# A four-layer graph network on one core: the last normalisation taken group by group with its squares on ScalarE, the neighbour weights applied before the counts, and the first chunk of counts put between the groups

**Profiler page.** How to read it: one execution, slowest core, us unless ns; L and a number is a source line. 1 busy time by engine, 2 the same in 40 slices (tenths; PEclk the granted TensorE clock), 3 DMA queues, 4 the chain that set the end, 5 groups by cost and what they waited for, 6 DMA issues and landing times.

```text
span 3922.1 us, 37110 instructions
## 1 busy us (share of the span) xinstructions
PE 2203.3 (56%) x11497; PEld 1368.2 (35%) x11497; DVE 1745.8 (45%) x2706; ACT 981.7 (25%) x1791; POOL 1607.2 (41%) x1664
## 2 busy tenths in 40 slices
PE   3111111111113666678989677777777777777389
PEld 2000000000001132454544455555555555555245
DVE  6121112111126223343423367666666666766742
ACT  0000000000001322200110145555555555555311
POOL 2766666666670000002000455555555555555300
PEclk7555555555555778878999788888888888888689
DMA  9999200000003978763358577777887777777443
GB/s 389 368 333 366 90 1 2 1 1 2 1 6 137 403 297 325 266 190 96 109 188 259 163 209 215 215 218 212 221 225 211 211 218 213 217 213 217 130 134 113
DMA packets 509104, 724.18 MB, mean 185 GB/s; under 512 B 70756, under 2 KB 366621, under 8 KB 509008
## 3 DMA queue, kind: packets, MB, share of 16 engines
q1 hardware_dynamic: 437444, 608.72, 47.2%
q0 software_dynamic: 65680, 109.05, 10.9%
q10 hardware_dynamic: 5884, 5.21, 0.4%
HBM read 402.27 MB, written 320.51 MB: 184 GB/s over the span
## 4 chain that ended last, share of the span: by engine, by line
PE 36%; another core or an unknown queue 28%; DVE 12%; issue 9%; DMA 8%; ACT 7%; SPq 0%; ACTq 0%; POOL 0%; DVEq 0%; POOLq 0%
PE PS L677 8%; DMA G<-adj_d 7%; PE PS L981 5%; PE PS L951 4%; PE PS L960 4%; PE PS L976 3%; PE PS L1006 2%; DVE V L1648 2%; PE PS L811 2%; PE PS L975 1%; DVE V L1649 1%; ACT OSF L1266 1%; ACT M L1259 1%; ACT D L1277 1%
## 5 line engine op out<-in xcount | busy, mean ns | idle before, releaser
L595 POOL DMA_INDIRECT G<-tab_sv,src_e x784 | 768.3, 980 | 648.7 <-PE PS L677 395.5
L605 POOL DMA_INDIRECT adj_d<-D,place x782 | 752.9, 963 | 410.3 <-issue 240.7
L733 PE MATMUL PS<-G,V 128*128 128x4 bf16 x391 | 41.8, 171 | 885.3 <-issue 488.5
L981 PE MATMUL PS<-M,ident 128*128 128x512 f32 x392 | 272.7, 785 | 334.3 <-ACT M L1259 247.4
L733 PEld LDWEIGHTS PS<-G,V 128*128 128x128 bf16 x391 | 33.6, 104 | 973.0 <-issue 529.2
L1656 DVE TENSOR_REDUCE D<-PS 128x8 f32<-128x24 f32 x98 | 17.5, 178 | 714.7 <-remote 710.8
L1955 DVE TENSOR_TENSOR_SCAN RB<-mring,RB,PS 128x512 f32<-128x512 bf16 x196 | 250.3, 1277 | 139.3 <-PE PS L981 132.6
L1935 DVE TENSOR_TENSOR_SCAN HTx<-PS,HTx,D 128x512 f32<-128x512 f32 x196 | 250.9, 1280 | 90.7 <-remote 49.2
L976 PE MATMUL PS<-VT 128*128 128x128 f32 x1568 | 287.1, 285 | 0.0
L595 POOL DMA_INDIRECT wlast<-wsum_d,last_i x25 | 23.9, 957 | 627.7 <-DVE last_i L1867 620.4
L1266 ACT ACTIVATE OSF<-PS 128x512 f32<-128x512 f32 x392 | 212.3, 593 | 269.9 <-PE PS L677 160.6
(11 more groups left out here) (402 smaller groups left out, 4694.3 us busy)
## 6 DMA issues: line engine op xcount, KB each, us to landing
frac_d<-OSF SPq DMA_DIRECT2D x196, 512.0 KB
adj_d<-RB SPq DMA_DIRECT2D x7, 12800.0 KB, 44.0
G<-adj_d SPq DMA_DIRECT2D x161, 512.0 KB, 6.1
run_d<-RB SPq DMA_DIRECT2D x4, 12992.0 KB
VT<-run_d SPq DMA_DIRECT2D x196, 256.0 KB
wts_d<-X SPq DMA_DIRECT2D x149, 256.0 KB, 6.3
mring<-cut_d SPq DMA_DIRECT2D x196, 128.0 KB
HTx<-seg_d SPq DMA_DIRECT2D x196, 128.0 KB
```

Of the source, the lines that this page charges most:

```text
L595: pool.indirect_dma_start(dest, None, table, bass.IndirectOffsetOnAxis(ap=idx, axis=0)).then_inc(done, 16)
L605: pool.indirect_dma_start(adj_d, bass.IndirectOffsetOnAxis(ap=place[:, 2 * w + k:2 * w + k + 1], axis=0), pay[:, w, k, :], None).then_inc( ...
L981: nc.tensor.matmul(PS[:, q, :], ident[:, :], Ee[:, q, :], start=False, stop=True, skip_group_check=True).then_inc(leaky, 1)
```

**Old kernel.**

| | us |
|---|---|
| median of three runs | 2889.89 |
| lowest and highest run | 2888.05, 2892.47 |
| the profiled execution: its span, first to last instruction | 3922.1 |

**Task.**

```python
h = jax.nn.relu(x @ W1 + b1)
msg = h[edge_src]
neigh_sum = jax.ops.segment_sum(msg, edge_dst, num_segments=n_dst)
deg = jax.ops.segment_sum(jnp.ones((edge_dst.shape[0],), h.dtype), edge_dst, num_segments=n_dst)
h_neigh = neigh_sum / jnp.maximum(deg, 1.0)[:, None]
h2 = jax.nn.relu(h @ W_self + h_neigh @ W_neigh + b_sage)
return jax.nn.relu(h2 @ W2 + b2)
```

**Patch.** The part after the attention is rewritten on four engines; other parts are touched in small ways.

1. `frac_d` gets one more row, numerators zero and denominators one (two small DMAs on SyncE's queue; `runz` is awaited for 96 and not 64). Nodes without edges now point to it: `last_i` is computed with one DVE instruction more in `places`. The factor `has` is gone from the last part.
2. DVE's `centre` stops at the centred row. ScalarE squares and sums each block (`squares`, `accum_out`), takes the Sqrt of that group, and after DVE's small reciprocal also makes the normalised blocks (`normal`).
3. `project` multiplies each block of the first layer's result by W_neigh, which leaves it with nodes on the partitions, so nothing is turned back; what is split and summed over the edges is this product. A second matmul in it gives the part by W_self.
4. One over the edge count is spread once before the groups (`spread`), and ScalarE keeps it in SBUF (`invrow`).
5. The 75 matmuls of chunk 0 stand between the groups (`tiles(g, half)`); `dense_pass` starts at its folding.
6. In `finish` TensorE has only `last_product` left, one group behind; DVE multiplies the aggregate and adds it to the part by W_self (`hsum`); ScalarE's Relu reads SBUF.
7. SyncE loads counts when the first gathered group is there. Three semaphores are merged into others (`srcd`, `carryd`, `dn0`).

TensorE's list for the groups, the core of the diff:

```diff
-            sp.wait_ge(hg, 2 * NG + 1)
+            sp.wait_ge(agg[0], 16 * KB(0))
             count_pass(1, list(range(NQ)))
...
-            for s in range(NG + 2):
-                if s < NG:
-                    pe.wait_ge(hg, 2 * NG + s + 1)
-                    turn_group(lambda b: H[:, b, :], s)
-                if 1 <= s <= NG:
-                    pe.wait_ge(tre, TRE_L2 + TAKEN_H[s - 1])
-                    if s >= 3:
-                        pe.wait_ge(mev, MEV_L3 + s - 2)
-                    first_layer(s - 1).then_inc(mm, 1)
-                    st["mm"] += 1
-                if s >= 2:
-                    pe.wait_ge(mev, MEV_L3 + s - 1)
-                    turn_group(lambda b: VT[:, b * P:(b + 1) * P], s - 2)
...
+            def project(g):
+                for k in range(KB(g)):
+                    nc.tensor.matmul(PS[:, 6 + g % 2, k * P:(k + 1) * P], VT[:, g * 512 + k * P:g * 512 + (k + 1) * P], WD[:, 3, :], start=True, stop=True)
+                if g >= 1:
+                    pe.wait_ge(mev, MEV_S[g - 1])
+                nc.tensor.matmul(PS[:, 5, 0:KB(g) * P], WD[:, 2, :], VT[:, g * 512:g * 512 + KB(g) * P], start=True, stop=True).then_inc(tv, 1)
...
+            for g in range(NG):
+                spread(g)
+            pe.wait_ge(scl, NG)
+            for s in range(NG):
+                pe.wait_ge(hg, 2 * NG + s + 1)
+                turn4(s % 2, [H[:, 4 * s + k, :] for k in range(KB(s))]).then_inc(tr, 1)
+                if s >= 2:
+                    tiles(s - 2, 0)
+                pe.wait_ge(tre, TRE_L2 + s + 1)
+                first_layer(s)
+                if s >= 2:
+                    tiles(s - 2, 1)
+                pe.wait_ge(mev, MEV_V[s])
+                if s >= 2:
+                    pe.wait_ge(hsr, 2 + NG + s - 1)
+                project(s)
+            for g in (NG - 2, NG - 1):
+                tiles(g, 0)
+                tiles(g, 1)
...
             def finish(g):
                 i = ORDER.index(g)
-                scale(g)
                 if i >= 1:
-                    hidden(i - 1)
-                if i >= 2:
-                    last_product(i - 2)
-            dense_pass(3, counts(3, 1, list(range(NQ))), finish)
-            hidden(NG - 1)
-            last_product(NG - 2)
+                    last_product(i - 1)
+            dense_pass(3, tile3, finish, (NBR,))
             last_product(NG - 1)
```

ScalarE's and DVE's lists for it:

```diff
+            def squares(g):
+                act.wait_ge(lnv, LN3 + g + 1)
+                for b in range(4 * g, 4 * g + KB(g)):
+                    last = nc.scalar.activation(H[:, b, :], A[:, b, :], ACT.Square, accum_out=tmpn[:, b:b + 1])
+                last.then_inc(sq, 1)
+                k = slice(4 * g, 4 * g + KB(g))
+                act.wait_ge(sq, g + 2)
+                nc.scalar.activation(rstd[:, k], tmpn[:, k], ACT.Sqrt, scale=1.0 / F, bias=epsc[:, 0:1]).then_inc(lns, 1)
...
+            for s in range(NG):
+                squares(s)
+                if s >= 1:
+                    leading(s - 1)
+                normal(s)
+                if s >= 1:
+                    self_part(s - 1)
+                act.wait_ge(tr, TRE_L2 + s + 1)
+                nc.scalar.activation(groups(HT)[s], PS[:, s % 2, 0:KB(s) * P], ACT.Copy).then_inc(tre, 1)
+                act.wait_ge(mm, MEV_L3 + s + 1)
+                nc.scalar.activation(groups(VT)[s], PS[:, 2 + s % 2, 0:KB(s) * P], ACT.Relu, bias=bcol[:, 0:1]).then_inc(mev, 1)
...
                 step(v.tensor_tensor(A[:, k, :], A[:, k, :], H[:, k, :], ALU.mult))
-                step(v.tensor_tensor(A[:, k, :], A[:, k, :], row(has, g), ALU.mult))
                 step(v.tensor_tensor(X[:, k, :], X[:, k, :], A[:, k, :], ALU.add))
-                stats(g, A)
...
+            for s in range(NG + 2):
+                if s < NG:
+                    centre(s)
+                if s >= 2:
+                    parts_left(s - 2)
+                if s < NG:
+                    dve.wait_ge(lns, LN3 + s + 1)
+                    v.reciprocal(rstd[:, block(s)], rstd[:, block(s)]).then_inc(scaled, 1)
...
-                v.tensor_tensor(AT[:, c], AT[:, c], PS[:, n % 2, 0:KB(g) * P], ALU.mult).then_inc(scl, 1)
-                st["inv"] += 1
+                step(v.tensor_tensor(AT[:, c], AT[:, c], invrow[:, c], ALU.mult))
+                v.tensor_tensor(HT[:, c], HT[:, c], AT[:, c], ALU.add).then_inc(hsum, 1)
```

More of the change, by code:

```diff
@@ L219, in build @@
         wflat = [w.rearrange("p c u -> p (c u)") for w in wslot]
-        resid = big[:, 0:NBR * F].rearrange("p (b f) -> p b f", f=F)
+        invrow = big[:, 0:NBR * P]
+        resid = [D01[:, k, 0:512] for k in range(2)]
         hotb = m2.bitcast(bf16).rearrange("p (s c) -> p s c", s=2)
@@ L924, in dense_pass @@
                 for s in range(NCH):
-                    first = early if s < 2 else 0
+                    first = early[s] if s < len(early) else 0
                     if s >= 2:
@@ L931, in dense_pass @@
                             turned(s - 1)
+                        if within is not None:
+                            within(s, b)
                         if s >= 1 and b == max(first + 4, 19):
@@ new lines, in project @@
+            def project(g):
[4 more added lines that the diff above has]
+                nc.tensor.matmul(PS[:, 5, 0:KB(g) * P], WD[:, 2, :], VT[:, g * 512:g * 512 + KB(g) * P], start=True, stop=True).then_inc(tv, 1)
+            tile3 = counts(3, 1, list(range(NQ)))
@@ new lines, in tiles @@
+            def tiles(g, half):
+                n = KB(g) // 2
+                for b in range(4 * g, 4 * g + n) if half == 0 else range(4 * g + n, 4 * g + KB(g)):
+                    tile3(0, b, PS[:, 4, 0:CWD(ORDER[0])])
+            pe.wait_ge(ev, NC)
+            for g in range(NG):
[14 more added lines that the diff above has]
+                project(s)
@@ L1233, in ln_sqrt, with take_agg @@
                 nc.scalar.activation(rstd[:, 0:NBR], tmpn[:, 0:NBR], ACT.Sqrt).then_inc(lns, 1)
-            def take_agg(d, cols, raw, after):
+            def take_agg(d, cols, raw, after, before=None):
                 for s in range(NCH + 1):
+                    if before is not None:
+                        before(s)
                     if s >= 1:
@@ L1485, in _ @@
             att_pass()
-            ln_sqrt(3 + NG)
-            for s in range(NG + 2):
-                if s < NG:
-                    take(groups(HT)[s:s + 1])
-                if 1 <= s <= NG:
-                    act.wait_ge(mm, state["mm"] + 1)
-                    nc.scalar.activation(groups(VT)[s - 1], PS[:, 6 + (s - 1) % 2, 0:KB(s - 1) * P], ACT.Relu, bias=bcol[:, 0:1]).then_inc(mev, 1)
-                    state["mm"] += 1
-                if s >= 2:
-                    take([V[:, 4 * (s - 2):4 * (s - 2) + KB(s - 2), :]])
+            for g in range(NG):
+                act.wait_ge(inv, g + 1)
+                nc.scalar.activation(groups(invrow)[g], PS[:, SPREAD[g], 0:KB(g) * P], ACT.Copy).then_inc(scl, 1)
@@ new lines, in squares, with normal @@
+            def squares(g):
[6 more added lines that the diff above has]
+                nc.scalar.activation(rstd[:, k], tmpn[:, k], ACT.Sqrt, scale=1.0 / F, bias=epsc[:, 0:1]).then_inc(lns, 1)
+            def normal(g):
+                act.wait_ge(scaled, g + 1)
+                for b in range(4 * g, 4 * g + KB(g)):
+                    last = nc.scalar.activation(H[:, b, :], A[:, b, :], ACT.Relu, scale=rstd[:, b:b + 1])
+                last.then_inc(hg, 1)
@@ L1910, in att_pass @@
                 dve.wait_ge(mm, MEV_L3)
-                v.memset(DN, 0.0).then_inc(dn0, 1)
-                dve.wait_ge(dn0, 1)
+                step(v.memset(DN, 0.0))
                 def heads(i, h, c):
@@ L2055, in _, with centre @@
             att_pass()
-            for g in range(NG):
+            def centre(g):
                 k = block(g)
@@ L2085, in finish @@
                 scale(g)
-                if i >= 3:
-                    residual(i - 3)
+                if i >= 2:
+                    residual(i - 2)
             dense_pass(3, finish)
-            for i in range(NG - 3, NG):
+            for i in range(NG - 2, NG):
                 residual(i)
```

108 lines of the change are left out of this document (56 added, 52 removed).

**After the run.** New time over old: 0.989, so faster.

The changed kernel takes 2856.39 us (median of four runs, 2853.13 to 2862.68), the kernel before 2890.59 in the same comparison (2888.05 to 2892.47): ratio 0.989, 95% interval 0.9872 to 0.9907, so 27 to 37 us less. The forecast was 2863, with 2853 to 2878 for 8 in 10. A second comparison later, with more runs, gave 2858.06 (six runs) against 2886.34 (eleven runs): 0.9907, interval 0.9888 to 0.9925.

The account below looks back on a forecast made before the run. DVE bounds the first stretch, TensorE the chunks, and a relay between engines the end. Gains of 11.3 + 10.7 + 5.0 - 0.3 = 26.7 us off 2889.9 gave 2863, with 2853 to 2878 for 8 in 10.

Parts of the forecast that it names:

- three regimes: Last part before the change: DVE busy alone, then groups passing through four engines, then TensorE-bound chunks 1 to 6.
- A: First reciprocal to first matmul of chunk 1: 86.8 us before, 75.5 predicted, a gain of 11.3.
- a gap is 2.2: DVE's wait for ScalarE between groups, from group 2 on: 2.1 us mostly hidden by a 1.80 us split, so 2.2.
- the ring: Project of one group awaits the previous group's split, behind the next centring, tying the engines together: 3 us behind last centring.
- my own signs of being wrong: Wrong if squares cost over 0.6, rounds are over 10 us, or chunks stay at 23.
- full-clock end of my range for A: First reciprocal to chunk 1 with full clock and squares at 0.29: 68.5 us, a gain of 18.
- the clock stays up and the squares are cheap: Rival for the groups, chance 0.15: first reciprocal to chunk 1 gains 18, the sum is 33, time 2856.
- The groups run at half clock: Rival, chance 0.13: first reciprocal to chunk 1 takes 92.5, a loss of 6; the sum is 9, time 2880.
- The table load: Behind group 0's squares on ScalarE, now awaited by DVE: 1.28 us, making that gap 3.4.
- B: TensorE-bound stretch of chunks 1 to 6, 131.5 us before: gains 10.7, cycle from 23.2 to 20.6, loads hidden.
- C: End of last fold to end of last add: 5.7 us in place of 10.7, a gain of 5.0.
- The small parts: One more DVE instruction in places, a memset and two small DMAs at the start: 0.3 us of loss at most.

Follow-up runs that it names:

- the small parts alone: Kernel before with only the extra frac_d row, its two DMAs and new last_i added and the factor has removed: 2882.38 us, ratio 0.9984.
- the kernel with the chunk work put back: Changed kernel with four spreading products and both hidden products again behind each chunk on TensorE, results unused: 2870.71 us, ratio 0.9951.
- the kernel with everything together: Changed kernel plus early table load, loosened project wait, and filler matmuls in the groups' gaps and ahead of last fold and last product: 2849.38 us, ratio 0.9873.
- the later profile of before: The kernel before run again without an edit, for a second profile: 2890.1 us, ratio 1.0013.
- the fillers stopped: Changed kernel with unused TensorE matmuls ahead of the first group and in the gaps of groups 0 and 1, none later: 2857.11 us, ratio 0.9886.

**Why the prediction was right, and where not.**

**The bound and its three regimes.** Right. What left DVE came off the first stretch (the small parts alone gave 4.6 of an expected 4.7), and what left TensorE came off the third one for one (12.0 put back, 12.0 longer).

**A, up to the last centred row.** The sum was 55.6 us; it came at 2709.70, 57.5 us in. Single costs were close. Centring takes 2657.98 + 0.69 - 2652.21 = 6.5 us (6.48 predicted). A square with its sum takes 0.32 per block, 1.29 for four from 2658.70 to 2659.99 (0.40 predicted; the reading of the sum, 0.19, runs in part beside the next square). The first gap was 3.0 with the reciprocal (3.4). The round with the table load is 9.50 (9.9), and undisturbed rounds are 8.2 (8.7). What failed was "a gap is 2.2" for every group from 2 on. Rounds 2, 3 and 5 are 9.8, 10.4 and 9.0. For round 3 the reason is in ScalarE's list:

```profile
2687.80 0.69 ACT L1533 ACTIVATE VT<-PS,bcol 128x512 f32<-128x512 f32 x1 [2.25 <-PE PS L1167]
2688.39 0.30 ACT L1504 ACTIVATE AH<-AH 128x128 f32<-128x128 f32 x1
```

The centred row of this group was there at 2685.46 + 0.69 = 2686.15, but its squares stand behind the Relu of the group before, which waits for TensorE's first-layer product. TensorE was behind, at half clock and with half of its twelve chunk-0 matmuls ahead of that product. Round 2 is the same at half clock, with no matmul of chunk 0 yet. With a clock at full from the start, the two take 8.28 and 8.21. Round 5 ran at full clock; there the hold in `project` cost the time, for TensorE waited for the split of the group before:

```profile
2698.47 1.13 PE L1171 MATMUL PS<-WD,VT 128*128 128x128 f32 x8 [2.21 <-DVE split L2110]
```

So the ring that I had put at 3 us behind the last centring works inside the rounds, on DVE's path. Round 3, at 10.4, meets one of my own signs of being wrong (rounds over 10 us); the forecast held all the same, because the part behind it had been put too high.

**A, behind it.** This is the step that failed most. I had 19.9 us: 14.4 for 11.2 of work at a clock of 0.78, and 5.5 of waits and ring. It was 2722.92 - 2709.70 = 13.2, of which TensorE is busy for 11.4 at a clock of 1.00:

```profile
2709.70:2722.92 13.22, 11.42 (x62) 6.82 (x63) 5.30 (x15) 5.52 (x16) 0.00 (x0) 1.00 0.26 79
```

So the work was sized right; its clock was 3.0 us too dear, and the waits, 1.8 for 5.5, were 3.7 too dear. The mean of 0.78 is close to the mean over all of A, 0.76, but it was the wrong form of estimate. The clock was at 0.50 for three rounds, where it cost nothing in rounds 0 and 1 and 1.5 us in round 2, and at 1.00 from round 4 on, where every matmul behind the last centring gained by it. The trace shows it rise within round 3. TensorE in that round, as a timeline and then by stretch:

```profile
2683.80 1.12 PE L681 MATMUL PS<-ident,AH 128*128 128x128 f32 x4 [1.85 <-ACT AH L1513]
2684.70 0.95 PE L957 MATMUL PS<-OSF,AH 128*128 128x444 bf16 x2
...
2686.74 1.02 PE L1167 MATMUL PS<-HTx,WD 128*128 128x512 f32 x2
```

```profile
2684.00:2686.00 2.00, 2.00 (x8) 1.25 (x8) 1.90 (x4) 0.82 (x2) 0.00 (x0) 0.50 0.00 0
2686.00:2688.00 2.00, 2.00 (x9) 0.84 (x7) 1.88 (x4) 0.20 (x1) 0.00 (x0) 0.86 0.02 4
```

It had worked without a gap from 2683.80 on, with matmuls of chunk 0 in it. The kernel without them there shows the other side: with gaps in each round the clock stayed at 0.50, and A was 89.8. But work without a gap is not all there is to it. In this same profile a stretch just as unbroken, and longer, raised nothing,

```profile
2678.16 2.08 PE L1171 MATMUL PS<-WD,VT 128*128 128x128 f32 x8 [0.78 <-ACT VT L1533]
2680.03 1.91 PE L1174 MATMUL PS<-VT,WD 128*128 128x512 f32 x2
```

and one of that kind did in the kernel with the chunk work put back. Net, A gained 16.1 and not 11.3: 1.9 us lost up to the last centring, 6.7 gained behind it. The full-clock end of my range for A was 68.5; the kernel with everything together comes to 65.1. (75 matmuls of 13.71/72 from 3757.54 end at 3771.8, and I wrote 3771.7; the trace of before has chunk 1 start at 3771.64, so A of 86.8 stands.)

**The rivals of the clock.** The median, 2856, is the number of the rival *the clock stays up and the squares are cheap*, but not for its reason. Its sum was 33 us, the last part shows 28.5 to 29.8, and three of six rounds ran at half clock. That the median lies 4 to 5 us lower than the last part alone would put it is the luck of that comparison's runs. *The groups run at half clock* was right for these three, and for all in the kernel without the matmuls between the groups: there A was 89.8 against the 92.5 of that rival. The Trainium skill, "TensorE: Matmul & The Clock Gate", Part 1, has throttled as the default and activity as what releases it. The trace agrees on the default, 0.50 in the stretch without a matmul, and each rise looked at here comes in or right behind unbroken work; but in eight stretches of 3.8 us without a gap, two here and six in the kernel with chunk 0 behind the groups, the clock did not rise.

**The table load.** It was taken at the row's 1.28, and the Sqrt starts at 2661.29, right behind 2659.99 + 1.28. The Trainium skill, "ScalarE: Activation LUTs", section "What ACT_TABLE_LOAD costs", has about 2.66 us with a drain; this trace shows no more than the load, and taking it out shortened DVE's wait by 1.27.

**B.** Right: the cycle is 2800.36 - 2779.74 = 20.6 us, TensorE is busy for all of 119.90 us, and the loads hide at 161 GB/s.

**C.** One step was missing, and the clock was not as assumed. I had taken the fold and the last product at full clock. Ahead of each TensorE waits, 2.7 and 2.1 us, and the mean clock of this stretch is 0.74: the fold takes 4.55 us for 2.87, and the last product 2854.04 to 2856.84, 2.8, for about 1.55. C is 7.6 and not 5.7. Of these 1.9 us, 1.3 are the clock of the last product. The rest is in ScalarE's list, and is there at full clock too, where C is 6.3: behind the last Relu of the hidden layer, 0.72 for the 0.63 I had, stands the Relu of the last product one group before, which empties the bank that TensorE needs next:

```profile
2852.69 0.72 ACT HTx L1540
2853.41 0.49 ACT AH L1545
```

These 0.49 us stand in no term of the prediction. The fold, which the prediction held constant, takes 1.7 more than in the earlier trace rows but 0.35 more than in the later profile of before.

**The small parts.** At most 0.3 of loss predicted; alone they give no loss beside the expected gain.

**Still open.** What makes the clock rise in round 2 in some executions and in round 3 in others, with up to 2 us of A between them, no run settles. Nor is it settled where the 5.9 us lie that part the gains of the two comparisons (34.2 and 28.3). The last part was equal in the two profiles of the changed kernel, but A alone can differ by 2 us through the clock, and the last product by 1.3, and the first reciprocal comes at different times; which of the two it was in the runs without a profile can't be seen.

**What to carry to other kernels.**

When idle time of TensorE is filled with its own later work, count two gains: the time of the work that is hidden, and the clock of the work around it; here they were 11 and, net, 8 us. Give the clock per stretch, each with its level, and not as a mean over stretches, for it costs only where TensorE is waited for: nothing in rounds 0 and 1, 1.5 and 2.2 us in the next two, and most behind the last centring and at the end. Before moving work to a less busy engine, read what stands ahead of it in that engine's list, since the squares waited there for TensorE and not for ScalarE's time, and the last product waited for the Relu of the product before it.

**What the runs showed of the hardware that was not expected.**

- The clock fell at the last fold of 24 matmuls, behind a wait of TensorE of 2.70 us, and not in every execution: 4.20 to 4.56 us in ten profiles, 2.87 or 2.88 in three, and both in the kernel before. With eleven filler matmuls ahead of it, in one profile, it took 2.89.
- With the same list for the groups, the clock rose behind 3.8 us of work without a gap on TensorE (both products in `project` of group 0) in one profile, and stayed at 0.50 behind the same work in others.
- The gain of a full clock was lost within two rounds when the fillers stopped: rounds of 8.2 at 1.00, one at 0.95, then one of 12.5 at 0.63, longer than any round of the changed kernel itself (10.4).
- A square with accumulation costs 0.32 us per 128x128 block; the instruction that reads the accumulator (0.19) overlaps the next square.
- The recording can stretch an execution by 1032 us (3922.1 against a run of 2889.89) and leave one part of it true to 1.2 us, which is the clock of one fold.
